# Moving the last group's shared expert from ahead of the routed experts to beside the final normalisation

### Which function is being tuned?

```python
x = x + layernorm(attention(layernorm(x), W_qkv, W_out))          # prefix sums over each sequence of 2048
h = layernorm(x)                                                  # 4096 tokens, width 512
shared = (silu(h @ sh_gate.T) * (h @ sh_up.T)) @ sh_down.T        # hidden width 1408
probs = softmax(h @ router.T); top_v, top_i = top_k(probs, 2)     # 8 experts
top_v = top_v / top_v.sum(-1)
out = sum over e of combine[:, e] * ((silu(gate_e(h)) * up_e(h)) @ down_e.T)   # hidden width 352
out = out + sigmoid(h @ shared_gate.T) * shared
x = x + layernorm(out)
```

### What does the change do?

- The shared expert of group 7 (22 units) leaves the tail. It runs after the last routed tile, interleaved with the final normalisation (`FINAL_ORDER`), and its output is added to the sums of group 7 in on-chip memory.
- The shared expert of group 6 is spread over group 7 (units 0 to 11, in a new `LAST_ORDER`) and the tail (units 12 to 21).
- Its weights come as 11 chunks of 1536 columns. While the groups run, the split chunks are stored to memory (`keep`), together with group 7's transposed rows; they are read back into places that the experts have left free (`chunk_load`), four ahead of the last tiles, three after tile 64, four after the last tile.
- One expert is split in the tail in place of three, and seven between the tiles in place of five. A split now begins one step earlier in its round, and the load ahead of it is issued one step later.
- In the final stage, the sums of a group go to one of five places, x2 is loaded per group, and the normalisation takes nine parts (`FINALS`: group, first and last tile, the unit at which its statistics start).

```diff
-EARLY = 3
+EARLY = 1
...
+LAST_ORDER = [("qkv", 0), ("logits", 0), ("sh", 0), ("top", 0), ("div", 0), ("qkv", 1), ("prefix", 0), ("sh", 1), ("rank", 0),
+              ("div", 1), ("sh", 2), ("qkv", 2), ("sh", 3), ("div", 2), ("sh", 4), ("qkv", 3), ("sh", 5), ("div", 3),
+              ("scatter", 0), ("sh", 6), ("out", 0), ("sh", 7), ("y_stats", 0), ("sh", 8), ("z", 0), ("add", 0), ("sh", 9),
+              ("x2_stats", 0), ("sh", 10), ("xn2", 0), ("sh", 11), ("xn2_T", 0)]
...
-        for p in range(NP):
-            items.insert(items.index(("sh", 2 * p + 1)) + 1, ("max", NP + p))
+        items = [item for item in LAST_ORDER]
+        for p in reversed(range(2 * NP)):
+            items.insert(items.index(("sh", p * 11 // (2 * NP))) + 1, ("max", p))
...
-TAIL_ORDER = [("logits", 0), ("top", 0), ("sh", 0), ("expert_scales", 0), ("prefix", 0), ("sh", 1), ("rank", 0),
-              ("sh", 2), ("scatter", 0), ("plan", 0)]
-TAIL_ORDER += [("sh", u) for u in range(3, 12)] + [("sh", 12), ("sh_out", 0)] + [("sh", u) for u in range(13, UNITS)]
-TAIL_ORDER += [("sh_last", 0), ("sh_end", 0), ("sh_out", 1)]
-for k in range(EARLY):
-    for p in reversed(range(NP)):
-        TAIL_ORDER.insert(TAIL_ORDER.index(("sh", 7 + 5 * k + p // 2)) + 1, ("split", k * NP + p))
-    if k + 2 <= EARLY:
-        TAIL_ORDER.insert(TAIL_ORDER.index(("split", k * NP + NP - 1)) + 1, ("load", k + 2))
-def build_program(nc, x, w_qkv, w_out, w_gates, w_sh_gate, w_sh_up, w_sh_down, w_gate_up, w_down_main, w_down_tail, out):
+TAIL_ORDER = [("logits", 0), ("top", 0), ("sh", 12), ("prefix", 0), ("sh_out", 0), ("sh", 13), ("rank", 0), ("scatter", 0),
+              ("expert_scales", 0), ("plan", 0), ("sh", 14), ("plan", 1), ("sh", 15), ("plan", 2)]
+TAIL_ORDER += [("sh", u) for u in range(16, UNITS)] + [("sh_last", 0), ("sh_end", 0), ("sh_out", 1)]
+for p in reversed(range(NP)):
+    TAIL_ORDER.insert(TAIL_ORDER.index(("sh", 18 + p // 2)) + 1, ("split", p))
+FINALS = [(0, 0, GT, 7), (1, 0, GT, 9), (2, 0, GT, 11), (3, 0, GT, 13), (GROUPS - 1, 0, HT_TILES, 15), (4, 0, GT, 16),
+          (5, 0, GT, 18), (6, 0, GT, 20), (GROUPS - 1, HT_TILES, GT, UNITS + 2)]
+FINAL_ORDER = []
...
+for u in range(UNITS + 5):
+    FINAL_ORDER += [("sh", u)] if u < UNITS else [("sh_last", 0), ("sh_end", 0), ("sh_out", 1)] if u == UNITS else []
+    if u == SHC + LAG:
+        FINAL_ORDER.append(("sh_out", 0))
+    for what, lag in (("add", 2), ("z", 1), ("stats", 0)):
+        FINAL_ORDER += [(what, f) for f, of in enumerate(FINALS) if of[3] + lag == u]
...
+            def keep(c, chunks):
+                sp.dma_start(sh_rows[:, bass.ds(c * SW, chunks * SW)],
+                             ew[:, bass.ds(c * SW + ATTN_END, chunks * SW)]).then_inc(s_kept, 16)
             def body(n, b, i, order):
                 for name, k in order:
+                    if name == "logits":
+                        if isinstance(n, int) and n == GROUPS:
+                            sp.wait_ge(s_t2a, GROUPS * (KC // 2))
+                            sp.wait_ge(s_t2v, GROUPS * (KC // 2))
+                            alone(sp, "sp")
+                            sp.dma_start(xn2T_rows, xnT_p.bitcast(F32)).then_inc(s_keptT, 16)
+                        elif not isinstance(n, int) or n < GROUPS - 1:
+                            if isinstance(n, int) or b:
+                                sp.wait_ge(s_wlo, SPLIT_ALL)
+                                alone(sp, "sp")
+                            keep((n - 1) * 2, 1 if isinstance(n, int) and n == GROUPS - 2 else 2)
...
-        SPLITS = {2: [0], 3: [1], 4: [2], 5: [3], 6: [4], 7: [5, 6]}
+        SPLITS = {1: [0], 2: [1], 3: [2], 4: [3], 5: [4], 6: [5, 6]}
...
-                tokens(m, 0, ROUND - 2)
+                tokens(m, 0, ROUND - 1)
                 sp.wait_ge(s_elo, m * NP + (EARLY + 1) * NP)
                 alone(sp, "sp")
                 load_expert(m + EARLY + 1, 1)
-                tokens(m, ROUND - 2, ROUND)
-            def x2_load(h, m, u):
-                b, t = u // GT, u % GT
-                sp.dma_start(row_tile(x2r[h], m * 2 + b, t), tile_of(x2_g, b, m + h * (STEPS // 2), t)).then_inc(s_fin_x2, 16)
-            with sp.Fori(SPLIT_ROUNDS - 1, SPLIT_ROUNDS) as m:
-                for u in range(ROUND):
-                    tokens(m, u, u + 1)
-                    x2_load(1, m - (SPLIT_ROUNDS - 1), u)
+                tokens(m, ROUND - 1, ROUND)
...
+            whole = (SLOT_TILES - AHEAD) // ROUND
+            for u in range(ROUND):
+                tokens(whole - 1, u, u + 1)
+                if u < 2:
+                    chunk_load(u)
+                elif u < 4:
+                    x2_load(u - 2)
             sp.wait_ge(s_elo, EXPERTS * NP)
-            whole = (SLOT_TILES - AHEAD) // ROUND
-            with sp.Fori(SPLIT_ROUNDS, whole) as m:
-                for u in range(ROUND):
-                    tokens(m, u, u + 1)
-                    x2_load(0, m - SPLIT_ROUNDS, u)
-            tokens(whole, 0, SLOT_TILES - AHEAD - whole * ROUND)
-            for u in range(ROUND):
-                sp.wait_ge(s_ey, 2 * TOK_TILES + u // 2)
-                x2_load(1, 1, u)
+            sp.dma_start(xn2T_f, xn2T_rows).then_inc(s_xn2f, 16)
+            for u in range(SLOT_TILES - AHEAD - whole * ROUND):
+                tokens(whole, u, u + 1)
+                if u < 2:
+                    chunk_load(2 + u)
+            sp.wait_ge(s_ey, 2 * TOK_TILES)
+            for c in range(4, 7):
+                chunk_load(c)
...
+        def chunk_load(c):
+            g = [a <= c < z for a, z in SHW_LOADS].index(True)
+            nc.sync.dma_start(sh_f[c], sh_rows[:, c * SW:(c + 1) * SW]).then_inc(s_shw[g], 16)
+        def x2_load(n):
+            nc.sync.dma_start(chunked(x2_of[n], GT), group_of(x2_g, n % 2, n // 2)).then_inc(s_fin_x2[x2_pair(n)], 16)
...
+            for c in range(7, SHC):
+                chunk_load(c)
+            x2_load(2)
+            x2_load(3)
+            def sums_load(n):
+                slot = n % ACC_SLOTS if n < GROUPS - 1 else ACC_SLOTS
+                sp.dma_start(chunked(acc_of[n], GT), group_of(ffn_g, n % 2, n // 2)).then_inc(s_fin_acc[slot], 16)
             sp.wait_ge(s_acc, 1)
-            for n in range(GROUPS):
-                if n >= 2:
-                    sp.wait_ge(s_fin_acc[n % 2], n // 2 * 16)
-                sp.dma_start(rows_of(acc, n), group_of(ffn_g, n % 2, n // 2)).then_inc(s_fin_acc[n % 2], 16)
-            def store(n, b, i, h, m):
-                for done, adds, a in ((s_fin_p, POOL_ADDS, 0), (s_fin, DVE_ADDS, POOL_ADDS[b])):
-                    sp.wait_ge(done, added(adds, b, i))
-                    alone(sp, "sp")
-                    sp.dma_start(group_of(out_g, b, i)[:, a:a + adds[b]], rows_of(x2r[h], m * 2 + b)[:, a:a + adds[b]])\
-                        .then_inc(s_fo, 16)
-            final_groups(sp.Fori, store)
-            sp.wait_ge(s_fo, 32 * GROUPS)
-        POOL_ADDS = (2, 3)
-        DVE_ADDS = tuple(GT - k for k in POOL_ADDS)
-        def added(adds, b, i):
-            return i * sum(adds) + sum(adds[:b + 1])
-        def final_steps(fori, ahead, begin, end):
-            def step(i, h, m, last=False):
-                n = i * 2
-                begin(n, 0)
-                ahead(n + 1, 1, i)
-                end(n, 0, i, h, m)
-                begin(n + 1, 1)
-                if not last:
-                    ahead(n + 2, 0, i + 1)
-                end(n + 1, 1, i, h, m)
-            ahead(0, 0, 0)
-            with fori(0, STEPS // 2) as m:
-                step(m, 0, m)
-            for m in range(STEPS // 2):
-                step(m + STEPS // 2, 1, m, m == STEPS // 2 - 1)
-        def final_groups(fori, group):
-            for h in range(2):
-                with fori(0, STEPS // 2) as m:
-                    for b in range(2):
-                        i = m + h * (STEPS // 2)
-                        group(i * 2 + b, b, i, h, m)
-        def rows_of(buffer, n):
-            return chunked(buffer[:, bass.ds(n * (GT * D), GT * D)], GT)
-        def row_tile(buffer, n, t):
-            return buffer[:, bass.ds(n * (GT * D) + t * D, D)]
+            for n in (0, 1, 2, 3, GROUPS - 1):
+                sums_load(n)
+            for n in (GROUPS - 1, 4, 5, 6):
+                x2_load(n)
+            for f, (n, a, z, _) in enumerate(FINALS):
+                sp.wait_ge(s_fin_p, final_pool_tiles(f + 1))
+                sp.wait_ge(s_fin, f + 1)
+                alone(sp, "sp")
+                sp.dma_start(group_of(out_g, n % 2, n // 2)[:, a:z], chunked(x2_of[n], GT)[:, a:z]).then_inc(s_fo, 16)
+                if n + ACC_SLOTS < GROUPS - 1:
+                    sums_load(n + ACC_SLOTS)
...
+                if name == "z":
+                    n, a, z, _ = FINALS[k]
+                    r = k % KINDS
+                    act.wait_ge(s_fnm, k + 1)
+                    for t in range(a, z):
+                        rows = row_tile(acc_of[n], t)
```

(82 more changed lines are left out.)

270 lines of the change are left out of this document (160 added, 110 removed).

### Where does the old version spend its time?

One profiled execution on the slowest core, in us unless ns is written; L12 is line 12 of the kernel. 1 busy time (PEld: TensorE's weight loads), 2 busy tenths in 40 slices (PEclk: granted clock), 3 DMA queues, 4 the chain that ended last, 5 costly groups with the idle time before them and its releaser, 6 DMA issues.

```text
span 1750.1 us, 31886 instructions
## 1 busy us (share of the span) xinstructions
PE 1539.2 (88%) x11161; PEld 1000.7 (57%) x11162; DVE 1066.3 (61%) x1892; ACT 673.9 (39%) x1072; POOL 581.8 (33%) x534
## 2 busy tenths in 40 slices
PE   2533999999999999999999999999999999999920
PEld 1212667667566666566666666766666665666610
DVE  6767776676676686487577576643455544443436
ACT  3124533533443533443453443333444444333314
POOL 2232224224233233232332322410343444444327
PEclk8766999999999999999999999999999999999965
DMA  8002101102101201201210211152456555655566
GB/s 360 1 0 72 34 29 59 61 30 73 39 26 61 62 25 48 69 28 41 78 30 17 79 55 40 62 185 75 69 127 131 126 132 115 130 128 108 121 178 230
DMA packets 71295, 145.88 MB, mean 83 GB/s; under 512 B 17936, under 2 KB 17936, under 8 KB 69648
## 3 DMA queue, kind: packets, MB, share of 16 engines
q1 hardware_dynamic: 52416, 103.13, 18.2%
q0 software_dynamic: 18768, 41.24, 12.0%
HBM read 91.32 MB, written 53.02 MB: 82 GB/s over the span
## 4 chain that ended last, share of the span: by engine, by line
PE 60%; DVE 15%; DMA 13%; issue 6%; POOL 2%; ACT 2%; POOLq 0%; DVEq 0%; ACTq 0%; SPq 0%
PE bank L1022 16%; PE bank L1024 15%; PE bank L1023 15%; DMA ffn_rows<-work,tok 12%; PE bank L1442 3%; PE bank L1443 3%; PE bank L1444 3%; DVE work L854 2%; DVE work L837 2%; PE bank L1031 2%; DVE work L742 1%; PE bank L1452 1%; DVE expert_w L760 1%; DVE expert_w L729 1%; DVE expert_max L944 1%
## 5 line engine op out<-in xcount | busy, mean ns | idle before, releaser
L1022 PE MATMUL bank<-work,expert_w 128*128 128x256 f16 (+1 forms) x1792 | 534.2, 298 | 33.7 <-ACT expert_w L648 17.4
L1023 PE MATMUL bank<-work,expert_w 128*128 128x256 f16 (+1 forms) x1792 | 534.1, 298 | 0.0
L1024 PE MATMUL bank<-work,expert_w 128*128 128x256 f16 (+1 forms) x1792 | 533.8, 298 | 0.0
L1442 PE MATMUL bank<-expert_w,work 128*128 (+1 forms) x781 | 259.6, 332 | 3.6 <-DVE work L1393 2.4
L1443 PE MATMUL bank<-expert_w,work 128*128 (+1 forms) x781 | 259.2, 332 | 0.0
L1444 PE MATMUL bank<-expert_w,work 128*128 (+1 forms) x781 | 259.2, 332 | 0.0
L1022 PEld LDWEIGHTS bank<-work,expert_w 128*128 128x128 f16 x1792 | 176.4, 98 | 114.0 <-issue 20.2
L1023 PEld LDWEIGHTS bank<-work,expert_w 128*128 128x128 f16 x1792 | 176.4, 98 | 77.9 <-issue 4.6
L1024 PEld LDWEIGHTS bank<-work,expert_w 128*128 128x128 f16 x1792 | 176.4, 98 | 64.2 <-issue 4.8
L1285 POOL DMA_INDIRECT ffn_rows<-work,tok x71 | 120.4, 1695 | 257.1 <-DVE work L1399 119.0
L688 ACT ACTIVATE expert_w<-bank,w_inv 128x256 f32<-128x256 f32 x176 | 82.5, 469 | 191.1 <-PE bank L1024 191.0
(11 more groups left out here) (187 smaller groups left out, 2416.1 us busy)
## 6 DMA issues: line engine op xcount, KB each, us to landing
expert_w<-w_gate_up_in SPq DMA_DIRECT2D x32, 352.0 KB, 3.1
work<-w_gate_up_in SPq DMA_DIRECT2D x8, 1408.0 KB, 6.9
work<-x_in SPq DMA_DIRECT2D x8, 1024.0 KB, 7.5
x_rows<-work SPq DMA_DIRECT2D x8, 1024.0 KB, 4.3
xn_rows<-work SPq DMA_DIRECT2D x8, 1024.0 KB, 4.4
ffn_rows<-expert_w SPq DMA_DIRECT2D x32, 256.0 KB, 2.1
expert_w<-ffn_rows SPq DMA_DIRECT2D x8, 1024.0 KB, 6.7
expert_w<-w_down_main_in SPq DMA_DIRECT2D x16, 256.0 KB, 2.6
```

The costliest lines, as they stand in the source:

```text
L1022: nc.tensor.matmul(bank, left[0], right[0], start=first, stop=False)
L1023: nc.tensor.matmul(bank, left[0], right[1], start=False, stop=False)
L1024: return nc.tensor.matmul(bank, left[1], right[0], start=False, stop=last)
L1442: nc.tensor.matmul(bank, left[0], right[0], start=first, stop=False)
```

### How fast was the old version?

| | |
|---|---|
| median of 3 runs | 1746.83 us |
| the profiled execution | 1752.23 us, span 1750.1 us, mean granted clock 0.947 |
| PE busy (matmul) | 1539.2 us, 88% |
| DVE, ACT, POOL busy | 1066.3, 673.9, 581.8 us |
| read from and written to memory | 91.32 MB, 53.02 MB |

### What was predicted before the run?

It took tail and routed tiles as bound by TensorE, the final stage by the sums' transfer and the statistics, root, scaling and add chain. 84 - 14 - 3 - 25 = 42 us less gave 1705 us, 8 times in 10 between 1690 and 1724.

### Did it help?

Change in run time: +1.0%.

The kernel became slower: 1768.6 us median of three runs (1763.64 to 1769.47) against 1746.83 us; the ratio, taken over all runs, is 1.0104, with a 95% interval of 1.0083 to 1.0126.

A forecast was written before the change was run, and what follows sets the result against it.

The forecast's parts named there:

- 84 us of TensorE work taken out ahead of the routed tiles: Group 7 and tail: 22 shared units leave, 10 from group 7's body and 12 from the tail, about 84 us.
- 14 us of new idle time: Group 7 and tail: fewer units to cover routing, plan and group 7's chain leave TensorE idle 14 us more.
- 3 us in the routed tiles: Routed tiles: weight loads of later experts have two steps less room, costing 3 us in all.
- 25 us by which the end grows: Final stage: 101 us in place of 76 us between the last matmul and the end, plus 25 us.
- the first pair of terms: Ahead of the routed tiles: 84 us of TensorE work removed, less 14 us of new idle time.
- A unit at 3.7 us, with edges 3.8: Shared units: 30 matmuls each at the tail's rate of 83 in 10 us, so 22 units are about 84 us.
- The term for units held up by the in-order lists of DVE and ACT: Final stage: units delayed by the in-order queues of DVE and ACT, allowed 3 us.
- The last half group: Final stage, after the 22 units: second half of group 7 scaled, measured, rooted, normalised, added and stored, about 14 us.
- the old end: Final stage of the kernel before: 76 us between the last matmul and the end.
- The transfers fit beside the final stage: Final stage: three or four chunks, eight groups in and eight out fit; sums can start some 13 us after the last tile.
- The way to the other side that the prediction named: Final stage: late kept weights and sums, TensorE at half clock, 84 us become 150, about 1770 us; slower had chance 0.02.

### Why was the prediction wrong?

The prediction said 1705 us (1690 to 1724) and a gain with a chance of 0.95; measured were 1768.6 us, a loss of 1%. Its sum was 84 us of TensorE work taken out ahead of the routed tiles, less 14 us of new idle time, less 3 us in the routed tiles, less 25 us by which the end grows. The step that failed is the first pair of terms, which took TensorE's work for time, and it is the main cause of the outcome: **of the 84 us only 33.7 us were won (first routed product at 1184.9 us in place of 1218.6), so 50.3 us were lost where 14 were allowed, because the stretches that the work was taken from do not follow TensorE once they have fewer units.** Of the 50.3 us, 32.2 lie in group 7, 15.8 in the tail behind it, and 2.3 ahead of both, where traces of the same code differ by up to 6 us.

- **Ten units out of group 7, 38 us: 5.8 us won.** Group 7 took 115.0 us with 22 units and 109.2 us with 12. Attention with its normalisations passes from ACT to DVE to POOL and back. With three quarters of the gate and up products of the 12 units left out, 16.5 us of TensorE's busy time less, group 7 took 107.6 us; with all 22 units put back, in the old order, 115.1 us. That TensorE was busy for 116.8 of 118 us in the kernel before was true, but it said nothing of how long the group takes without the units. Two things were not taken apart: the new order of the group's steps, and the clock, as TensorE with its new gaps had a mean granted clock of 0.85 there in place of 1.00.
- **14 measured pieces of weights among 12 units in place of 22: 11.8 us of those 109.2.** With the pieces left out group 7 took 97.4 us. The prediction did not speak of them. Each piece waits for a load through a single buffer, 3.0 us and 4.8 us on the chain, and DVE, which goes in order, waits for it ahead of attention's statistics: 14.9 us in all, 4.9 us in the kernel before. The rest, 97.4 us, was not taken apart.
- **Twelve units out of the tail, 46 us: 30.2 us won.** Missed in reading the order: the reduction that gives the experts' scale had moved behind the eight list scatters. DVE waited 18.5 us for it, TensorE 18.5 us for DVE, and then ran at the lower clock for a while (a mean of 0.65 of full from 1150 to 1160 us, products of 0.43 us where 0.22 us is usual). By the Trainium skill, "TensorE: Matmul & The Clock Gate", Part 1, TensorE has 1.2 GHz after idling and 2.4 GHz when busy; the trace agrees, with a granted clock of 0.50 in the idle 10 us. With the reduction alone put back ahead of the scatters, the tail took 47.9 us in place of 68.7 and the kernel 1745.96 us, ratio 1.0006 to the kernel before. Had it stood there from the start, the change would have been neither a gain nor a loss. Little more is to be had there: with no unit left in it the tail took 44.0 us.
- **A unit at 3.7 us, with edges 3.8: somewhat too small.** 83 matmuls in 10 us would give 3.6 us for 30. Two units follow each other every 3.9 us in the kernel before (the first down product of one at 1182.48 us, of the next at 1186.39), so 22 are 86 us and not 84.
- **The routed tiles, 3 us allowed: the mechanism was right, the size small.** They took 8.1 us more, 2.6 us of which are the unit's products now among them, so 5.5 us. The prediction put them down to later weight loads, and the weights of later experts did come late: ACT waited 15.5 us for them in the changed kernel and not at all before. TensorE waited 11.4 us for DVE's copy of a tile's hidden rows, in place of 2.4 us; that copy shares DVE's list with the splits, seven experts now and five before. This is read from the traces and tested by no run.
- **The end grows, 25 us predicted: the mechanism was right, one term far too small.** 22 units, then half a group normalised and stored. Counted like the prediction, with the first unit's gate and up products, which stand ahead of the last tile's down product, the end grew by 37.4 + 2.6 = 40.0 us. The term for units held up by the in-order lists of DVE and ACT was 3 us and measured 15.4 us: with the normalisation of groups 0 to 6 left out, the stretch took 99.7 us in place of 115.1. The units themselves took 90.4 us where 84 were counted; 2 us of that are the size of a unit, and some is the half clock after the two longest waits. The last half group took 11.9 us after the last product, 14 were said, and the old end was 77.7 us and not 76. The largest single wait, 7.4 us, is at the turn from the first half to the second, where the output banks are emptied late, behind ACT's scalings for another group.
- **The transfers fit beside the final stage: right.** 26.9 MB moved in it, and neither TensorE nor DVE nor ACT waited for a transfer. With all chunk loads still made but the other groups' normalisation left out, TensorE waited 2.4 us in all.

Put together: 36.3 us of the 84 fewer than allowed, 15.0 us more at the end, 2.5 us more in the tiles, 53.8 us in all, which is what lies between the predicted 42 us of gain and the 11.8 us of loss of the profiled execution.

The way to the other side that the prediction named, late weights and sums in the final stage with the half clock behind them, ended at about 1770 us. That this is near the measured time is chance: no weights and sums came late there, and the clock was at 0.50 only after waits for DVE, from 1700 to 1705 us and at the end. Two thirds of what was missing, 36.3 of 53.8 us, were lost ahead of the routed tiles, in the stretch that was held to be bound by TensorE.

### What carries over to other kernels?

Work taken off a full engine gives back time only until the next chain is the longest: before counting it, walk through the stretch as if that work were not there, hand-off by hand-off, and take the longer of the two. When filler work is thinned out, everything that was spaced by it (here loads through a single buffer) comes closer together and starts to wait. And when an order list is rewritten, check for each engine what its small items that others wait for now stand behind: one reduction of 0.38 us behind eight scatters cost 17.6 us of the span.

### What did the runs show of the hardware?

POOL's reduction over partitions started 7.0 us after the last scatter's issue had ended (1138.9 to 1145.9 us), with nothing to wait for in the trace. The lines of its source show when its configuration came in:

```profile
L570 POOLq MODIFY_POOL_CONFIG  x2: 43/43/43, 1139.1 to 1139.1; - x2
L570 POOL PARTITION_ALL_REDUCE w_amax<-w_max x1: 377/377/377, 1145.9 to 1145.9; - x1
```

From there to the reduction are 6.8 us. With the reduction put ahead of the scatters the configuration was there at 1107.2 us and the reduction ran at 1122.5 us, when DVE's value had come, so nothing of it showed; in the kernel before it was the same (1115.0 and 1124.8 us). The Trainium skill, "GPSIMD Engine Reference", 2.1 Instruction dispatch, says that the first call of a freshly loaded kernel pays a load of about 6 us that no instruction of the profile shows.

The same trace has the same reduction twice more, near its start, with arithmetic ahead of it and no scatter. POOL stands idle for as long there, again with nothing to wait for:

```profile
71.19 0.37 POOL L570 PARTITION_ALL_REDUCE w_amax<-w_max  x1 [5.87 <-issue]
```

```profile
96.33 0.38 POOL L570 PARTITION_ALL_REDUCE w_amax<-w_max  x1 [5.91 <-issue]
```

The configuration came in at 65.6 and 90.7 us, 5.6 us before each. So the wait belongs to the reduction and not to the scatters, and it comes at later calls too. Every one of the four calls brings its own configuration; if each of them loads the code afresh, the trace agrees with the load by that page in size. Behind the scatters, the last of which was still landing, it was 1.2 us longer; what made these 1.2 us no run shows.
